# Summing the stream and two expert results by identity products in PSUM at the end of a token-mixing network

**Trace summary.** The page is one execution under the profiler, slowest core; times in us unless marked ns, Lnnn a source line. Parts: engine busy times, 40 slices in busy tenths (PEclk is TensorE's granted clock), DMA queues, the critical chain, the costliest instruction groups (busy, mean ns, idle before and its releaser), DMA issues.

```text
span 530.2 us, 9545 instructions
## 1 busy us (share of the span) xinstructions
PE 475.2 (90%) x3210; PEld 418.8 (79%) x3210; DVE 320.1 (60%) x821; ACT 215.6 (41%) x549; POOL 227.9 (43%) x193
## 2 busy tenths in 40 slices
PE   3999999999999999998898799899997886899953
PEld 2699999995899999985687567699797865678832
DVE  5955672475546762486655588735547557388733
ACT  1670000653450002465466265743632223367622
POOL 2605772910007770742326135704237167437652
PEclk9999999999999999998998699999999887999995
DMA  8997004000000002312000000000041212322116
GB/s 303 318 316 261 3 1 150 1 1 1 0 1 2 1 1 93 108 41 88 1 1 1 1 2 0 1 1 2 1 175 55 60 42 64 91 73 73 43 47 208
DMA packets 19183, 34.89 MB, mean 66 GB/s; under 512 B 5251, under 2 KB 14597, under 8 KB 18497
## 3 DMA queue, kind: packets, MB, share of 16 engines
q1 hardware_dynamic: 14528, 28.05, 16.7%
q0 software_dynamic: 2336, 4.46, 2.5%
q10 hardware_dynamic: 2272, 1.77, 1.0%
HBM read 28.97 MB, written 16.45 MB: 86 GB/s over the span
## 4 chain that ended last, share of the span: by engine, by line
PE 76%; DVE 9%; ACT 5%; issue 3%; DMA 3%; POOL 2%; DVEq 1%; SPq 0%; ACTq 0%; POOLq 0%
PE bank L798 20%; PE bank L761 4%; PE bank L897 4%; PE bank L899 3%; PE bank L898 3%; PE bank L767 3%; PE bank L861 3%; PE bank L1102 3%; PE bank L835 3%; PE bank L745 3%; PE bank L1254 3%; PE bank L1117 2%; PE bank L811 2%; PE bank L786 2%; ACT part L1502 2%
## 5 line engine op out<-in xcount | busy, mean ns | idle before, releaser
L574 POOL TENSOR_TENSOR ring<-band,pw 128x640 f32<-128x640 f32 x54 | 85.1, 1601 | 109.2 <-PE bank L798 89.7
L798 PE MATMUL bank<-ring,G 128*128 128x128 f32 x960 | 107.5, 275 | 0.0
L798 PEld LDWEIGHTS bank<-ring,G 128*128 128x128 f32 x960 | 107.4, 192 | 0.0
L574 DVE TENSOR_TENSOR ring<-band,pw 128x640 f32<-128x640 f32 x42 | 58.5, 1426 | 12.5 <-PE bank L798 12.5
L703 POOL DMA_INDIRECT y_hbm<-ys,y_row x39 | 38.8, 994 | 27.2 <-ACT ys L1613 14.8
L687 POOL DMA_INDIRECT rows_hbm<-xn_tm,slot x32 | 31.3, 979 | 40.9 <-DVE slot L2119 31.7
L1298 ACT ACTIVATE A<-bank 128x512 f32<-128x512 f32 x12 | 7.2, 597 | 92.0 <-PE bank L798 92.0
L2259 DVE TENSOR_TENSOR hb<-bank,b 128x512 f32<-128x512 f32 x39 | 26.9, 690 | 13.8 <-PE bank L899 10.5
L1597 ACT ACTIVATE sil<-hb 128x256 f32<-128x256 f32 x39 | 16.3, 418 | 32.9 <-DVE hb L2259 32.7
L1657 DVE COPY A<-bank 128x512 f32<-128x512 f32 x12 | 8.3, 691 | 34.8 <-PE bank L798 34.8
L654 POOL TENSOR_TENSOR xl<-xnT,xh 128x512 fp32r<-128x512 f32 x8 | 10.7, 1338 | 34.2 <-ACT xh L1298 34.2
(11 more groups left out here) (302 smaller groups left out, 1115.7 us busy)
## 6 DMA issues: line engine op xcount, KB each, us to landing
rows_hbm<-in_pad SPq DMA_DIRECT2D x16, 651.8 KB, 16.3
rows<-rows_hbm SPq DMA_DIRECT2D x39, 66.0 KB, 1.9
W1r<-in_W SPq DMA_DIRECT2D x8, 256.0 KB, 2.9
b<-in_b SPq DMA_DIRECT2D x1, 2048.0 KB, 8.1
band<-in_band SPq DMA_DIRECT2D x4, 480.0 KB, 8.0
band<-in_band SPq DMA_DIRECT2D x1, 1920.0 KB, 9.9
W<-in_W SPq DMA_DIRECT2D x1, 1024.0 KB, 4.7
y_in<-y_hbm SPq DMA_DIRECT2D x4, 256.0 KB, 6.7
```

The costliest lines, as they stand in the source:

```text
L574: return eng.tensor_tensor(ring[:, (layer * NG + g) % RING].rearrange("p k (c w) -> p k c w", c=GC), band[:, g].unsqueeze(2).to_broadcast( ...
L798: ins = pe.matmul(p[:, i * P:(i + 1) * P], G[:, g, kh * B:kh * B + P], ring[:, (layer * NG + g) % RING, kh], start=(kh == 0), stop=(kh == ...
```

**Starting point.**

| quantity | value |
|---|---|
| median of three runs | 531.03 us |
| profiled execution: its time | 531.98 us |
| profiled execution: its span | 530.2 us |
| busy TensorE (matmuls) | 475.2 us, 90% |
| busy VectorE | 320.1 us, 60% |
| busy ScalarE | 215.6 us, 41% |
| busy GpSimd | 227.9 us, 43% |
| mean granted TensorE clock | 0.958 |
| loads of the results issued, first to last | 513.95 to 515.28 us |
| from issue to landing, least / median / most | 4.6 / 6.9 / 8.5 us |

**Reference program.**

```python
    t = t + _L3_attn_ref(...)
    t = t + _L3_ffn_ref(_ln_t(t), ...)     # two of eight experts per token
    x = _from_tokens(t, x)                 # tokens x channels -> channels x pixels

# in _L3_ffn_ref
    act = jax.nn.silu(a) * g
    expert_out = jnp.einsum('bsef,efd->bsed', act, W2) + b2
    return jnp.einsum('bse,bsed->bsd', weights_per_expert, expert_out)
```

**Change tried.** The additions on VectorE and GpSimd are taken out. For each tile TensorE now makes three products with the identity as the moving operand and the stream's tile, the first result's tile and the second result's tile as weights, which accumulate in the same columns of a PSUM bank. The wait for each result stands in the instruction stream of TensorE ahead of its product. The copies, the stores, the loads of the results and their order are as they were.

```diff
         @block.gpsimd
...
-            wait(pool, emptied(("cb", 1, 1)))
-            xs = X_tm[:, TPS:2 * TPS]
-            pool.wait_ge(y_in_sem[1][0], 16)
-            pool.tensor_tensor(xs, xs, y_in[1][:, 0], ALU.add).then_inc(first_added, 1)
-            pool.wait_ge(first_added, 1)
-            pool.wait_ge(y_in_sem[1][1], 16)
-            pool.tensor_tensor(xs, xs, y_in[1][:, 1], ALU.add).then_inc(y_added_pool, 1)
...
             def turn_back(s):
 
-                if s == 1:
-                    pe.wait_ge(y_added_pool, 1)
-                else:
-                    pe.wait_ge(y_added, max(1, s))
                 for i in range(2):
                     key = ("F", s, i)
                     p = bank_for(key)
+                    wait(pe, emptied(("cb", 1, s)))
                     for j in range(HALF):
-                        ins = pe.transpose(p[:, j * P:(j + 1) * P], X_tm[:, TPS * s + HALF * i + j], ident[:])
+                        tile = HALF * i + j
+                        pe.matmul(p[:, j * P:(j + 1) * P], X_tm[:, TPS * s + tile], ident[:], start=True, stop=False)
+                        for k in range(2):
+                            pe.wait_ge(y_in_sem[s][k], 16)
+                            ins = pe.matmul(p[:, j * P:(j + 1) * P], y_in[s][:, k, tile], ident[:], start=False, stop=(k == 1))
                     fills(ins, key)
...
-            def add_y(s):
-                xs = X_tm[:, TPS * s:TPS * s + TPS]
-                dve.wait_ge(y_in_sem[s][0], 16)
-                settle(dve.tensor_tensor(xs, xs, y_in[s][:, 0], ALU.add))
-                dve.wait_ge(y_in_sem[s][1], 16)
-                dve.tensor_tensor(xs, xs, y_in[s][:, 1], ALU.add).then_inc(y_added, 1)
...
-            for s in (0, 2, 3):
-                add_y(s)
             finished(NS - 1)
```

More of the change, by code:

```diff
@@ L437, in build @@
         fin_dve = sem("finished_by_dve")
-        y_added = sem("y_added")
-        y_added_pool = sem("y_added_pool")
-        first_added = sem("first_y_added_pool")
         rows_hbm = nc.dram_tensor("rows_hbm", (SLOTS, ROW), F32, kind="Internal").ap()
```

**Predicted.** TensorE was to bound the tail: of 46 products after the landing, 10 in 4.5 us at the low clock and 36 in 8.1 us, ending near 533.1 instead of 526.9, span up 6.2 us; forecast 537.2 us, between 534.8 and 541.0.

**After the run.** Run time went up by 1.3%.

The changed kernel takes 537.69 us (median of four runs, 536.46 to 538.93) against 531.02 us, a ratio of 1.0129 with a 95% interval of 1.0107 to 1.0151. It is 6.7 us slower. The profiled execution has a span of 537.1 us against 530.2.

The account below looks back on a forecast made before the run.

Parts of the forecast that it names:

- The change takes the additions off the chain: Kernel's end: results return from HBM, are added, turned by TensorE, copied, stored; the last addition, 0.69 us, leaves this sequence.
- A product costs two records: TensorE's identity products: two records of 0.112 us each at full clock, so 0.224 us per product.
- At half clock a product costs about 0.46 us: TensorE after the results land, clock at 0.50: one-record transposes come about 0.23 us apart, so a product costs about 0.46.
- The low level lasts some 4.5 us and 10 products: TensorE's tail: clock at 0.50 for 4.5 us, some 10 products, read from an earlier stretch (446.7 to 451.6 us).
- TensorE ends near 533.1 us, and the span grows by 6.2 us: Kernel's tail: 10 products at the low clock, then 36 in 8.1 us; TensorE ends near 533.1 instead of 526.9.
- TensorE can do only two products ahead of the second landing: TensorE works in order and the first tile waits for both results: two products before 520.5 us, 46 remain.
- At full clock from the start the loss would be 4 us: TensorE's tail: 4 us of growth at full clock from the start, about 15 us at half clock throughout.
- The strongest way to no loss: TensorE's tail: one-record products, 20 at the low clock, the rest in 2.9 us; end near 527.9, time about 532.

**Why the prediction was right.**

The main cause of the slowdown: TensorE became the bound of the tail. The change gives it 48 products of two records each where it had 16 transposes of one record each, and 46 of them can run only when the second result of the first block has landed. In the trace TensorE works from 520.42 us to 533.8 us without a gap, and the last copy starts at 533.92 us instead of 526.96. With the same operations and waits but one record each (transposes in place of products) the tail, counted from the first load of the results to the end of the span, took 16.4 us; with two records each 23.3 us; the kernel before 16.2 us. By an estimate from the spacings of the records, some 1.5 of the 6.9 us between the two are owed to a clock that rose sooner behind the transposes.

Counted in that way, the 7.1 us between before and after are made up of three parts:

- Leaving all additions out and transposing the stream alone gave 15.2 us. So the additions that the change takes off VectorE and GpSimd were worth 1.0 us; the rest of them had been hidden behind the landing of the results.
- With the clock kept up by ten dummy products of 512 columns ahead of the landing, the tail took 20.3 us. So the records at the full clock cost 20.3 - 15.2 = 5.1 us. This compares two clocks, as the run without additions made its 16 transposes at 0.50: at the full clock its last eight would take, as an estimate (0.112 us apart instead of 0.213), 0.8 us less, and the records would come to 5.9 us.
- The change itself took 23.3 us. So the low clock of the first 6 us cost 3.0 us.

Each part is a difference of single profiled executions. The timed runs agree in order with wider bounds: the ratio to the kernel before is 1.0129 (1.0107 to 1.0151) for the change, 1.0090 (1.0058 to 1.0122) with the clock kept up by the ten dummies, and 0.9990 (0.9964 to 1.0016) with the additions left out. The first two intervals overlap and the third holds 1, so the 3.0 us of the low clock and the 1.0 us of the additions rest on the traces alone. Two other tries to keep the clock up, with 34 and with 50 dummy products of 128 columns, did not shorten the time (538.34 and 538.31 us): the results were loaded some 2 us later, and 34 ended too early while 50 themselves held TensorE.

Point by point:

- *The change takes the additions off the chain, 0.69 us for the last one.* Near in size: leaving them all out shortened the tail by 1.0 us, since the last results land only shortly before VectorE adds them.
- *A product costs two records, 0.224 us at the full clock.* Right: a tile's three products took 0.67 us at 1.00.
- *At half clock a product costs about 0.46 us.* A little high: three took 1.28 us, 0.427 each. The 0.23 us is the mean spacing of a block's four transposes in the trace before, whose first step is longer (0.27 us) than the other two (0.213).
- *The low level lasts some 4.5 us and 10 products.* Too short: it lasted to 526.4 us, 6 us and 14 products. This is the term that was mis-sized. It was read from a single rise of the clock in an earlier stretch, and that rise took 4.9 us by its rows (446.7 to 451.6 us), of which the sum used 4.5 without a reason. After the landing the clock stood low for 2.8 us with transposes in place of products, for 3.4 with 34 dummies ahead, for 5.9 with seven products moved ahead and for 6.0 under the change.
- *TensorE ends near 533.1 us, and the span grows by 6.2 us.* TensorE ended at 533.8 us, and the span grew by 6.9 us. Ten products at 0.46 and 36 at 0.224 make 12.7 us; 14 at 0.427 and 32 at 0.224 make 13.1 us. The two errors in the low clock, the shorter product and the longer stretch, work against each other; that the forecast of 537.2 us stood only 0.5 us below the measured 537.69 is luck in part, while the mechanism was the forecast one.
- *TensorE can do only two products ahead of the second landing.* Right. Seven more moved ahead of the wait took 1.5 us off the tail, the price of seven products at the full clock (1.6 us), and the time was 535.84 us; the order of the waits added nothing to that.
- *At full clock from the start the loss would be 4 us.* Right: with the clock kept up by the ten wide dummies the tail was 4.1 us longer than before, and the time 4.5 us above that of the kernel before.
- *The strongest way to no loss: a product that goes through as a transpose does, at about 532 us, or 530 with the clock up earlier.* It was not what happened, but the mechanism was sound: with transposes in place of the products the time was 533.77 us and the ratio to the kernel before 1.0027 (0.9991 to 1.0063).

**What to carry to other kernels.**

Before moving additions into PSUM, count what they cost where they stand: here they were almost hidden behind the landing of the data and worth 1.0 us, while the products that replaced them cost 8.1 us. A float32 product with the identity is two records where a transpose is one, so summing three terms while transposing made 96 records where there had been 16. Here TensorE's first 6 us of work after an idle stretch ran at the half clock and cost 3.0 us more than at the full one; price such a start at the half clock, and give its length a range, as it went from 2.8 to 6.0 us in these traces.

**What the runs showed of the hardware.**

The clock does not rise after a fixed amount of work: it took some 6 us from the first dense product under the change, and some 3 us from the first dense transpose when the products were transposes. Transposes alone lifted it there (0.50 at 519 us, 1.00 from 522 us). The Trainium skill's page "TensorE: Matmul & The Clock Gate", in "Part 4: PE-mode transpose", says that the full clock does not engage for transposes; this trace differs, and the measurement decides here.

The dummy products had a cost elsewhere. With 34 and with 50 of them, of 128 columns each, the last scatter took 4.2 and 4.0 us to land, and with ten wide dummies, which kept TensorE at work for 8.75 us, 2.2 us, as without any. In both traces with the long wait an instruction load of 0.02 MB stands inside it; with the ten wide ones it does not. The DMA view of the 50 dummies in that stretch (kind of queue, packets, MB, share of the 16 engines):

```profile
q8 instruction: 1, 0.02, 1.4%
q0 software_dynamic: 64, 0.00, 1.2%
...
y_hbm<-ys,y_row POOLq DMA_INDIRECT x1, 4.0
```

The kernel before has such a case without dummies: its scatter issued at 498.03 us, with an instruction load of 0.02 MB in its flight, landed after 3.8 us, and the one issued at 496.75, with none, after 2.2. That the instruction load is what held the landing back was not tested by itself.
